# Routing a mixture-of-experts layer by a map from slot to token instead of a table of scattered rows

### What is the reference?

```python
# L1 graph layer: mean over the edges, projection, norm
summed = segment_sum(x[src], dst, num_segments=n)
agg = summed / maximum(deg, 1.0)[:, None]
out = concatenate([x, agg], -1) @ weight
x = x + out / norm(out, axis=-1, keepdims=True) + bias
# L1 experts: top 1 of 8, capacity C = ceil(1.25 * T / 8)
xl = layernorm(x)
probs = softmax(xl @ gate_w + gate_b)
idx = argmax(probs); prb = probs[idx]
pos = cumsum(one_hot(idx))[idx] - 1           # place in the queue of its expert
kept = pos < C
buf = zeros((E, C, D)).at[idx, where(kept, pos, C)].set(xl, mode='drop')
hmid = relu(einsum('ecd,edf->ecf', buf, w1) + b1)
ybuf = einsum('ecf,efd->ecd', hmid, w2) + b2
y = ybuf[idx, minimum(pos, C - 1)] * (prb * kept)[:, None]
x = x + nan_to_num(y, nan=0.0, posinf=1e4, neginf=-1e4)
```

### What was edited?

`mean_route` writes normed rows (`xl2`) and residual rows with their probability (`x3p`) in token order, by SyncE, two plain stores a tile. From each tile's slots VectorE makes two matrices of 128 by 128, one that is one-hot in slot mod 128 and one that holds token + 1 at the column slot div 128, and TensorE adds their product to a map in PSUM. After the last tile the map becomes two tables in SBUF: `get`, the token of a slot (0 where it is empty), and `put`, the same with an index out of range where it is empty. In `experts` GpSimd gathers a chunk's rows by `get`, two gathers of 128 rows for each of the two arrays, copies residual and probability to the place they had before, and scatters results by `put`. The table `buf`, its fill in `attend_mix` and the scatter in `mean_route` are gone.

```diff
--- attend_mix, SyncE
-                    if e == 6:
-                        sp.dma_start(scratch["buf"][bass.ds(q.n * (FILL * P), FILL * P), :].rearrange("(t p) f -> p t f", p=P),
-                                     fill[:, :].rearrange("p (x f) -> p x f", x=1).to_broadcast([P, FILL, XW])).then_inc(filled, 16)
--- mean_route, SyncE
+            def keep(n, par):
+                sp.wait_ge(oh_ok, n + 1)
+                hold(sp, passed)
+                sp.dma_start(rows(scratch["xl2"], n), XR[par][:, 0:D]).then_inc(kept[par], 16)
+                sp.dma_start(rows(scratch["x3p"], n), XR[par][:, D:XW]).then_inc(kept[par], 16)
             def tile(n, half, par, minis):
                 if not (isinstance(n, int) and n == NT - 1):
                     stage(n + 1, 1 - par)
+                if has(n, 2):
+                    keep(n - 2, par)
--- mean_route, GpSimd
-            def scatter(n, half, par):
-                gp.wait_ge(slot_ok, n + 1)
-                hold(gp, passed)
-                gp.indirect_dma_start(out=scratch["buf"], out_offset=bass.IndirectOffsetOnAxis(ap=slot_i[par][:, 0:1], axis=0),
-                                      in_=XR[par][:, :], in_offset=None,
-                                      bounds_check=NX * SLOTS - 1, oob_is_err=False).then_inc(sent[par], 16)
             def tile(n, half, par, minis):
                 gp.wait_ge(staged[par], half * 32 + 32)
                 hold(gp, passed)
                 for c in range(MC):
                     for j in range(c * MW, (c + 1) * MW):
                         fetch(j, par, j, src_s[par], gathered[par][c])
-                    if c == 2 and has(n, 2):
-                        scatter(n - 2, half - 1, par)
--- mean_route, VectorE (finish)
-                    v.wait_ge(sent[par], half * 16)
+                    v.wait_ge(kept[par], half * 32)
...
-                v.wait_ge(tok_ok, n + 5)
-                hold(v, passed)
-                step(nc.vector.tensor_copy(XR[par][:, 2 * D + 1:XW], tok[par][:, :]))
...
-                nc.vector.scalar_tensor_tensor(slot_i[par][:, :], first[:, :], float(SLOTS), pos[:, :], MUL, ADD).then_inc(slot_ok, 1)
+                step(nc.vector.scalar_tensor_tensor(slot[:, :], first[:, :], float(SLOTS), pos[:, :], MUL, ADD))
+                step(nc.vector.tensor_scalar(col_i[:, :], slot[:, :], 1.0 / P, 0.5 / P - 0.5, MUL, ADD))
+                step(nc.vector.tensor_copy(col[:, :], col_i[:, :]))
+                step(nc.vector.scalar_tensor_tensor(place[:, :], col[:, :], -float(P), slot[:, :], MUL, ADD))
+                if has(n, 2):
+                    v.wait_ge(mapped, n - 1)
+                    hold(v, passed)
+                v.wait_ge(tok_ok, n + 5)
+                hold(v, passed)
+                step(nc.vector.tensor_scalar(in_place[par][:, :], k["iota"][:, :], place[:, :], None, ALU.is_equal))
+                step(nc.vector.tensor_scalar(in_col[par][:, :], k["iota"][:, :], col[:, :], tok[par][:, :], ALU.is_equal, MUL))
+                v.sem_inc(slot_ok, 1)
--- mean_route, TensorE
+            def enter(n, par):
+                pe.wait_ge(slot_ok, n + 1)
+                hold(pe, passed)
+                nc.tensor.matmul(ps_map[:, 0:P], in_place[par][:, :], in_col[par][:, :], start=False, stop=False).then_inc(mapped, 1)
             def tile(n, half, par, minis):
...
                     if c == 0 and has(n, 2):
                         position(n - 2, par)
+                    if c == 2 and has(n, 2):
+                        enter(n - 2, par)
--- experts, SyncE
-            def chunk(g, row, e, par, first):
-                sp.wait_ge(T_ok, g + 1)
-                sp.dma_start(XN[:, :, :], rows(row)[:, :, 0:D]).then_inc(n_in, 16)
-                sp.wait_ge(r_free, g + 1)
-                sp.wait_ge(r_in, g * 16 + 16)
-                sp.dma_start(XB[:, bass.ds(g % 2, 1), :, :].rearrange("p x t f -> p (x t) f"), rows(row)[:, :, D:XW]).then_inc(r_in, 16)
--- experts, GpSimd
+            def fetch(g, col):
+                gp.wait_ge(T_ok, g + 1)
+                hold(gp, passed)
+                gp.tensor_copy(get[:, :], k["get"][:, bass.ds(col, CT)]).then_inc(get_ok, 1)
+                gp.wait_ge(get_ok, g + 1)
+                hold(gp, passed)
+                for to, of, done in ((XN, "xl2", n_in), (got, "x3p", got_in)):
+                    for j in range(CT):
+                        gp.indirect_dma_start(out=to[:, j, :], out_offset=None, in_=scratch[of],
+                                              in_offset=bass.IndirectOffsetOnAxis(ap=get[:, j:j + 1], axis=0)).then_inc(done, 16)
...
+            def chunk(g, col, e, par, first):
+                fetch(g, col)
+                send(g)
+                gp.wait_ge(r_free, g + 1)
+                hold(gp, passed)
+                gp.tensor_copy(put[:, bass.ds(g % 2, 1), :].rearrange("p x t -> p (x t)"), k["put"][:, bass.ds(col, CT)]).then_inc(put_ok, 1)
+                gp.wait_ge(n_in, g * (16 * CT) + 16 * CT)
+                hold(gp, passed)
+                gp.wait_ge(got_in, g * (16 * CT) + 16 * CT)
...
+                gp.tensor_copy(XB[:, bass.ds(g % 2, 1), :, :].rearrange("p x t f -> p (x t) f"), got[:, :, :]).then_inc(r_in, 1)
```

More of the change, by code:

```diff
@@ L67 @@
 GM = 2
-FILL = -(-NX * SLOTS // (NT // GM * P))
-XW = 2 * D + 2
+XW = 2 * D + 1
+COLS = NX * SLOTS // P
+assert COLS <= P
 FAR = 1 << 16
@@ L117, in build @@
         k["chunks"] = sbuf(top, "chunks", [1, NX], I32)
+        k["get"] = sbuf(top, "get", [P, COLS], I32)
+        k["put"] = sbuf(top, "put", [P, COLS], I32)
         with ExitStack() as first:
@@ L1109, in attend_mix @@
     mhalf = sbuf(ctx, "mhalf4", [P, GM])
-    fill = sbuf(ctx, "fill", [P, XW])
     ring = sbuf(ctx, "m_ring", [P, WT, TA])
@@ L1162, in attend_mix @@
     x2_out = [s_(f"x2_out{i}") for i in pair]
-    passed, filled, fill_ok = map(s_, ("passed", "filled", "fill_ok"))
+    passed = s_("passed")
     h1_high, XT_low, h1_low, h2_low = map(s_, ("h1_high", "XT_low", "h1_low", "h2_low"))
@@ L1235, in _ @@
                 first_turn(sp, k, x2_out[i], 2)
-            sp.wait_ge(fill_ok, 2)
             groups(sp, body)
             store(last, 2 * Q)
-            sp.wait_ge(filled, 16 * Q)
             sp.wait_ge(x2_out[0], 32 * ((Q + 1) // 2) + 32)
@@ L1246, in _ @@
             gp.iota(col_i[:, :], [[P, 1]], base=0, channel_multiplier=1).then_inc(const, 1)
-            gp.memset(fill[:, 0:XW - 1], 0.0).then_inc(fill_ok, 1)
-            gp.memset(fill[:, XW - 1:XW], float(FAR)).then_inc(fill_ok, 1)
             gp.wait_ge(const, 2)
@@ L1753, in mean_route @@
     lm, nm, es, er, first, pos, over = map(small, ("lm", "nm", "es", "er", "first", "pos", "over"))
+    slot, col, place = map(small, ("slot", "col", "place"))
+    col_i = small("col_i", 1, I32)
+    in_place = [sbuf(ctx, f"rin_place{i}", [P, P]) for i in pair]
+    in_col = [sbuf(ctx, f"rin_col{i}", [P, P]) for i in pair]
+    none = sbuf(ctx, "rnone", [P, COLS])
+    held = sbuf(ctx, "rheld", [P, COLS])
     oh = small("oh", NX, BF16)
     before_ = [small(f"before{i}", NX, BF16) for i in pair]
-    slot_i = [small(f"slot_i{i}", 1, I32) for i in pair]
     xT = sbuf(ctx, "rxT", [P, D])
@@ L1764, in mean_route @@
     ps_c = psum(ctx, "r_ps_c")
+    ps_map = psum(ctx, "r_ps_map")
     def s_(name):
@@ L1776, in mean_route @@
     x_out = [s_(f"x_out{i}") for i in pair]
-    sent = [sem(ctx, f"r_sent{i}", pool_dma=True) for i in pair]
+    kept = [s_(f"kept{i}") for i in pair]
+    mapped, maps_ok = map(s_, ("mapped", "maps_ok"))
     w_in, const, tok_ok, ss_ok, x3_ok = map(s_, ("w_in", "const", "tok_ok", "ss_ok", "x3_ok"))
@@ L1848, in _ @@
             tiles(sp, "r_sp", tile)
+            for par in pair:
+                keep(NT - 2 + par, par)
+            for par in pair:
+                sp.wait_ge(kept[par], 32 * (NT // 2))
         @block.gpsimd
@@ L1888, in _ @@
             tiles(gp, "r_pool", tile)
[L1889 to L1892, removed]
         @block.vector
@@ L1899, in _ @@
             for par in pair:
-                nc.vector.tensor_scalar(tok[par][:, :], tok_i[:, :], float((par - 2) * P), None, ADD).then_inc(tok_ok, 1)
+                nc.vector.tensor_scalar(tok[par][:, :], tok_i[:, :], float((par - 2) * P + 1), None, ADD).then_inc(tok_ok, 1)
                 nc.vector.memset(rows_[par][:, :, D:NR], 1.0).then_inc(blank, 1)
@@ L1920, in finish @@
             def finish(n, half, par):
-                STEPS = 35
+                STEPS = 40
                 c = [0]
@@ L2013, in _ @@
                 pass
+            v.wait_ge(maps_ok, 1)
+            nc.vector.tensor_copy(held[:, :], ps_map[:, 0:COLS]).then_inc(tot_ok, 1)
+            v.wait_ge(tot_ok, 1)
+            nc.vector.tensor_scalar(none[:, :], held[:, :], 0.0, float(FAR), ALU.is_equal, MUL).then_inc(tot_ok, 1)
+            nc.vector.tensor_scalar(k["get"][:, :], held[:, :], -1.0, 0.0, ADD, MAX).then_inc(tot_ok, 1)
+            v.wait_ge(tot_ok, 3)
```

(85 more changed lines are left out.)

### What did one profiled run look like?

The page is one execution under the profiler, slowest core; times in us unless marked ns, Lnnn a source line. Parts: engine busy times, 40 slices in busy tenths (PEclk is TensorE's granted clock), DMA queues, the critical chain, the costliest instruction groups (busy, mean ns, idle before and its releaser), DMA issues. The chain is left out here.

```text
span 7967.9 us, 121635 instructions
## 1 busy us (share of the span) xinstructions
PE 5365.3 (67%) x32110; PEld 4775.2 (60%) x32111; DVE 4431.5 (56%) x11425; ACT 1816.1 (23%) x4248; POOL 4107.7 (52%) x4038
## 2 busy tenths in 40 slices
PE   5258888898898888888964444444444444444787
PEld 4248888888887888888863333333333333333787
DVE  6347777777776777777753333333333333333666
ACT  3103333333333333333330000000000000000454
POOL 1455556555555555555615555555555555554111
PEclk9569999999999999999987666667666666676899
DMA  7544444444444444444413333333333322332321
GB/s 213 141 113 129 132 115 130 131 122 129 129 127 120 129 123 127 129 128 124 129 53 95 94 93 95 93 93 94 92 89 91 90 85 85 85 87 73 97 86 47
DMA packets 655379, 863.66 MB, mean 108 GB/s; under 512 B 284046, under 2 KB 463712, under 8 KB 654322
## 3 DMA queue, kind: packets, MB, share of 16 engines
q0 software_dynamic: 183296, 501.40, 22.9%
q1 hardware_dynamic: 440572, 320.89, 14.6%
q10 hardware_dynamic: 31094, 35.88, 1.3%
HBM read 714.85 MB, written 155.09 MB: 109 GB/s over the span
## 5 line engine op out<-in xcount | busy, mean ns | idle before, releaser
L1257 POOL DMA_INDIRECT m_ring<-tab_a,m_src x1764 | 1952.5, 1107 | 1471.7 <-DMA m_dstb<-dst_p 909.7
L1862 POOL DMA_INDIRECT eb_rows<-tab_b,eb_src x1568 | 1542.5, 984 | 483.4 <-issue 477.5
L2033 PE MATMUL eb_acc<-eb_rows,eb_S 128*128 128x257 f32 x3528 | 1136.1, 474 | 493.0 <-issue 268.7
L2033 PEld LDWEIGHTS eb_acc<-eb_rows,eb_S 128*128 128x128 f32 x3528 | 806.3, 240 | 689.5 <-issue 553.2
L1551 PE MATMUL m_acc<-m_V,m_S 128*128 128x264 f32 x3528 | 897.7, 399 | 27.1 <-issue 26.0
L1551 PEld LDWEIGHTS m_acc<-m_V,m_S 128*128 128x128 f32 x3528 | 665.8, 197 | 140.3 <-issue 44.5
L2070 PE MATMUL r_ps_c<-roh,tri 128*128 128x8 bf16 x98 | 16.3, 166 | 1065.1 <-issue 601.3
L538 DVE TENSOR_TENSOR mh_low<-mh_full,mh_high 128x512 fp32r<-128x512 f32 x784 | 542.7, 692 | 308.3 <-ACT mh_full L1676 215.4
L1676 ACT ACTIVATE mh_high<-m_ps,bn_b,bn_s 128x256 fp32r<-128x256 f32 x784 | 441.4, 563 | 1170.9 <-PE m_ps L550 621.6
L2070 PEld LDWEIGHTS r_ps_c<-roh,tri 128*128 128x128 bf16 x98 | 10.2, 104 | 1089.1 <-issue 1089.1
L1665 ACT ACTIVATE mh_full<-m_ps,bn_b,bn_s 128x256 f32<-128x256 f32 x784 | 399.9, 561 | 1005.6 <-DVE mh_low L538 409.8
(11 more groups left out here) (348 smaller groups left out, 11689.9 us busy)
## 6 DMA issues: line engine op xcount, KB each, us to landing
m_dstb<-dst_p SPq DMA_DIRECT2D x196, 320.0 KB
m_dstb<-dst_p SPq DMA_DIRECT2D x196, 256.0 KB
buf<-fill SPq DMA_DIRECT2D x49, 771.0 KB
m_ring<-tab_a,m_src POOLq DMA_INDIRECT x1764
eb_rows<-tab_b,eb_src POOLq DMA_INDIRECT x1568
xw_stage<-in_L_ffn_w_dram ACTq DMA_DIRECT2D x16, 1024.0 KB
over<-b_blank SPq DMA_DIRECT2D x9, 1452.0 KB
mOV<-over SPq DMA_DIRECT2D x49, 264.0 KB
```

What stands on the lines that cost most here:

```text
L1257: gp.indirect_dma_start(out=ring[:, j, :], out_offset=None, in_=scratch["tab_a"], in_offset=bass.IndirectOffsetOnAxis(ap=src[:, j:j + 1], ...
L1862: gp.indirect_dma_start(out=rows_[par][:, to, 0:D], out_offset=None, in_=scratch["tab_b"], in_offset=bass.IndirectOffsetOnAxis(ap=index[:, ...
L2033: return nc.tensor.matmul(ps_acc[par][:, 0:NR], S[par][:, j, :], rows_[par][:, j, :], start=start, stop=False)
```

### What were the times without the change?

| | |
|---|---|
| median of 3 runs | 7972.73 us (7964.06 to 7992.74) |
| profiled execution, its own time | 7969.64 us |
| its span in the profile | 7967.9 us |
| busy, share of the span: TensorE / weight load / VectorE | 67% / 60% / 56% |
| busy, share of the span: ScalarE / GpSimd | 23% / 52% |
| 4100 to 7100 us (in `mean_route`): TensorE / VectorE / GpSimd busy | 1392 / 1057 / 1697 us |
| granted clock of TensorE in that stretch | 0.69 |
| 7300 to 7972 us (`experts` for the most part): TensorE / VectorE / GpSimd busy | 509 / 415 / 97 us |

### What happened to the run time?

Run time went up by 2.8%.

| | before | after |
|---|---|---|
| median, us | 7979.32 (7946.41 to 7993.12, 10 runs) | 8194.89 (8162.78 to 8223.77, 9 runs) |
| ratio, 95% interval | | 1.028 (1.0258 to 1.0302) |
| span of the profiled execution, us | 7967.9 | 8246.3 |

The change was forecast as 5% faster and is 2.8% slower; the medians are 215.6 us apart. First, the phases. The instruction of `e_i` is among the first of the routing phase, the copy of `xb1T` stands at the head of the experts; these rows are answers for the two tiles, of before and then of after (line, engine, operation, durations in ns, first and last start in us).

The account below looks back on a forecast made before the run. The prediction took routing to be bound by a loop of waits between GpSimd and VectorE, not by an engine. Its sum was 7973 - 400 (loop) + 40 (map) + 20 (experts) - 20 (fill) = about 7,610 us, range 7,100 to 8,100.

Parts of the forecast that it names:

- The step that failed: Routing: the change takes GpSimd out of the loop of waits; at most 928 us goes, about 400 us expected.
- That VectorE waits for a pause of the gathers: Routing: VectorE stands still ahead of the logits until 1.8 us after a burst's last gather is issued; 14.4 us.
- the 9.5 us a tile: Routing: GpSimd's time on the scatter and its wait for VectorE's slot; at most all goes, about 4 us expected.
- The 14.4 us that the prediction read for VectorE's stall: Routing: time VectorE was taken to stand still ahead of the router's logits in a tile.
- The other way named: Routing: VectorE starves through 18 gathers instead of 12, tile grows some 6 us, about 8,560 us; slower had chance 0.26.
- The experts: Experts: four gathers, 5.1 us, must fit into GpSimd's 11.4 us of waiting; tight, so 20 us charged.
- The two small terms: Routing: VectorE's added steps for the map, 40 us charged; layer 0: the fill that vanishes, 20 us saved.

### Why was the prediction wrong?

**The main cause.** The change took away GpSimd's wait for the router's slot and with it what had hidden another wait. Before, GpSimd paused between a tile's third and fourth chunk of gathers (822 us in all, and 106 us of scatter), and while it paused and then issued four gathers with indices at hand, SyncE's load of the indices of the tile's last pair landed; the pair waited 67 us in all. After, the four gathers run ahead with the burst, and the pause stands at the pair: 1138 us there alone, 143 us more than scatter, slot wait and the pair's wait had cost together (995 us), in a routing phase that grew by 149 us. The load stands late in SyncE's program, behind two new stores that wait for the router and behind two row loads. With nothing but a wait for the router put back at the scatter's old place, the ratio to the kernel before went from 1.028 to 1.002 (0.9992 to 1.0046). That the place of the pause decides is shown by this; how it pays is shown in part only, since the added wait also splits the burst of gathers and shortens VectorE's wait for the router's logits (from 6.9 to 2.3 us after the products, on the mean), and no run separates this from the covered load.

**The step that failed.** The prediction saw a loop in which VectorE waits for a pause of the gathers and GpSimd for VectorE's slot, and said that the change takes GpSimd out of it; of the 928 us that GpSimd spent there it booked 400. GpSimd stayed in the loop by another way, which the diff showed and which was not followed: SyncE's new store waits for the router's choice, and the pair's index load is issued behind it. GpSimd's wait at the pair grew from 67 to 1138 us. Yet the store alone is not the cause: with the store moved behind the index loads the kernel got no better (ratio 1.0375), since SyncE's loads also wait for TensorE and for what follows from it. With the index loads first and the store last in SyncE's order the ratio fell to 1.009.

**That VectorE waits for a pause of the gathers held, but not that this wait can simply be booked.** Before, VectorE took up the router's logits within 3.5 us of the end of a burst in 92 of 93 tiles; with a gap put into the burst of the kernel before it went on in the gap, and the wait halved (1024 to 520 us in 3000 us). The time stayed (ratio 1.0021, 0.9996 to 1.0045). In every second tile the slot then came in time and the tile took 26.8 us; in the others ScalarE was held up at the projection instead (11.0 us) and the tile took 36.7 us. So a part of the 9.5 us a tile can be had, but the next wait of the loop took its place. The 14.4 us that the prediction read for VectorE's stall came from a long tile; the mean was 10.9 us (1063.7 us over 98 tiles).

**The other way named had the burst wrong.** It was that VectorE starves through an unbroken burst of 18 gathers instead of 12, and that the tile grows by some 6 us. Bursts had not been of 12: before, GpSimd stood still only ahead of the scatter, so a burst was the scatter, four gathers, the pair and the next tile's 12, 19 transfers in all; after, it is 18. The burst did not grow, and VectorE's wait after the router's products fell from 8.4 to 6.9 us on the mean. The slower time that this rival named came, by 1.6 us a tile (32.2 to 33.8) and through the pair's indices.

**The experts were under-priced.** Four gathers were thought to fit into GpSimd's free time, at a charge of 20 us. The phase grew from 583 to 633 us, and in the four other profiles that gather the experts' rows by the map it took 625 to 628 us; so 42 to 50 us. By the waits, what the estimate left out is the order: GpSimd stands until the results have landed (85 us in all, up to 5.7 us a chunk) before it copies and gathers on, and TensorE waits some 47 us for the gathered rows, where it had waited 5. No run changed that order.

**The two small terms are not settled.** The map was priced at 40 us, for five small steps and two large ones where the diff adds three and two; without it routing took 33 us less, in one profile of each, so the agreement is in part luck. The fill was priced at 20 us; with it put back the ratio was 1.026 (1.0208 to 1.0311) against 1.028, too wide to see 20 us. In sum, the two profiles are 278 us apart: 149 us in routing, 50 us in the experts, and 79 us in what precedes routing, for which no run named a cause. The medians are 215.6 us apart, so some 60 us of these belong to the two executions that were profiled, and no run tells in which phase.

**Instruction loads don't explain the stall.** VectorE's stall stands right behind a loop's branch, but the kernel before moved nothing by the instruction queues (q8 and q14 on its page) in this stretch; these are all of its queues from 4300 to 7300 us (packets, MB, share of 16 engines):

```profile
q0 software_dynamic: 87033, 232.57, 26.7%
q1 hardware_dynamic: 79776, 25.85, 3.7%
q10 hardware_dynamic: 13248, 12.06, 1.2%
```

The Trainium skill, "Runtime: NRT & Kernel Launch", section "Instruction fetch mechanics", says that a taken branch whose target is not in the loaded window forces a fetch by DMA before execution goes on; these rows show no such fetch.

### What carries over to other kernels?

A wait that ends late on one engine may be hiding a load on another queue: before taking it away, list what the engine meets next, who issues that, and what stands ahead of it in that queue. Try small index loads first in a queue's order and stores that wait for a late result last (both together took the ratio from 1.028 to 1.009), and look at the stretch again, since the loads may wait for the same signals: the store moved alone gained nothing. An idle time that is part of a loop of waits is an upper bound that says little; try the loop by putting the wait back without its work, and look at single tiles, since a mean of 31.5 us hid tiles of 26.8 and 36.7 us.

### What did the runs show of the hardware?

In these traces an engine that waits for TensorE can stand still during a long burst of GpSimd's indirect gathers, though the records of TensorE's products have long ended. (The profile models these ends, so it isn't shown whether the products or their signals were late.) Where such a wait outlasted the burst, the engine went on about 3.2 us after the last gather's record had ended (median 3.1 us before and 3.2 us after). It doesn't always last so long: after the change VectorE took up the logits within a running burst in 35 of 94 tiles, and with the gap put into the kernel before, ScalarE took up the projection within one in 36 of the 48 tiles in which it was late. Which engine is caught goes with what falls into the later part of the burst: VectorE at the logits before (8.4 us from the router's products, on the mean), ScalarE at the projection (8.0 us on the mean, 13.8 at most) once the store was moved behind the index loads, while the same projection reached ScalarE in 0.12 us before. In that run the logits, some 2.3 us into a burst, came through in 0.15 us. Before, the DMA engines were busy for 0.32 of the time from 4300 to 7300 us and for 0.42 within a burst (5545.6 to 5563.0 us), which speaks against their bandwidth; why the waits are long is open, and no run here tells.
